# A skip term kept in PSUM, norms applied by ScalarE and a filler dealt out by list, in a Mamba decoder kernel

**Profile.** How to read it: one execution, slowest core, us unless ns; L and a number is a source line. 1 busy time by engine, 2 the same in 40 slices (tenths; PEclk the granted TensorE clock), 3 DMA queues, 4 the chain that set the end, 5 groups by cost and what they waited for, 6 DMA issues and landing times.

```text
span 3163.1 us, 34709 instructions
## 1 busy us (share of the span) xinstructions
PE 2777.4 (88%) x10928; PEld 1569.8 (50%) x10928; DVE 2691.1 (85%) x3630; ACT 1629.4 (52%) x2698; POOL 1850.6 (59%) x820
## 2 busy tenths in 40 slices
PE   8967889899978998998988788778887999999996
PEld 4434555455545555554555445444544555555553
DVE  2369999999999999999999999999974877877785
ACT  2346556465545646564555555446533555555553
POOL 1169778687857777785877688678841212221221
PEclk9988999999989999999999898888988999999998
DMA  5442333333242342424233231422202211111110
GB/s 170 131 106 75 100 94 102 118 106 107 89 139 80 102 131 78 126 82 142 80 102 103 63 108 61 128 88 74 67 14 87 73 60 60 53 60 60 60 54 26
DMA packets 132872, 281.27 MB, mean 89 GB/s; under 512 B 12528, under 2 KB 12656, under 8 KB 132224
## 3 DMA queue, kind: packets, MB, share of 16 engines
q1 hardware_dynamic: 132736, 279.59, 28.8%
HBM read 245.86 MB, written 33.69 MB: 88 GB/s over the span
## 4 chain that ended last, share of the span: by engine, by line
PE 49%; DVE 37%; issue 11%; ACT 1%; DMA 0%; POOL 0%; DVEq 0%; SPq 0%; POOLq 0%; ACTq 0%
DVE arena L1143 19%; PE banks L432 15%; DVE arena L1158 8%; PE banks L456 6%; PE banks L509 6%; PE banks L597 3%; PE banks L640 3%; PE banks L553 3%; PE banks L578 3%; PE banks L608 2%; PE banks L469 2%; PE banks L568 1%; DVE arena L1086 1%; DVE rbuf L1171 1%; DVE arena L1252 1%
## 5 line engine op out<-in xcount | busy, mean ns | idle before, releaser
L1056 POOL TENSOR_TENSOR arena<-arena 128x2048 f32<-128x2048 f32 x256 | 1162.8, 4543 | 97.2 <-PE banks L509 97.1
L1143 DVE TENSOR_TENSOR_SCAN arena<-banks,arena 128x512 f32<-128x512 f32 x1024 | 1190.0, 1202 | 9.5 <-POOL arena L1056 9.2
L908 ACT ACTIVATE banks<-arena,a_sb 128x508 f32<-128x508 f32 x1024 | 700.8, 684 | 924.7 <-DVE arena L1143 924.2
L432 PE MATMUL banks<-arena 128*128 128x512 f32 x2048 | 970.2, 613 | 12.3 <-DMA arena<-in_xT 8.1
L509 PE MATMUL banks<-ident,arena 128*128 128x128 f32 x4096 | 593.1, 290 | 214.4 <-DVE arena L1158 134.8
L509 PEld LDWEIGHTS banks<-ident,arena 128*128 128x128 f32 x4096 | 506.8, 149 | 496.5 <-issue 214.6
L1158 DVE SCALAR_TENSOR_TENSOR arena<-banks,cg,arena 128x512 f32<-128x512 f32 x720 | 509.9, 735 | 95.0 <-PE banks L509 94.2
L432 PEld LDWEIGHTS banks<-arena 128*128 128x128 f32 x2048 | 383.2, 199 | 383.0 <-issue 378.1
L1013 POOL TENSOR_TENSOR arena<-arena 128x512 f32<-128x512 f32 x240 | 305.3, 1272 | 395.9 <-ACT arena L761 392.6
L456 PE MATMUL banks<-arena 128*128 128x512 f32 x1024 | 493.7, 620 | 41.0 <-DVE arena L1134 19.7
L1067 POOL TENSOR_TENSOR arena<-arena 128x512 f32<-128x512 f32 x128 | 141.2, 1103 | 458.9 <-DVE arena L1309 458.9
(11 more groups left out here) (130 smaller groups left out, 2813.8 us busy)
## 6 DMA issues: line engine op xcount, KB each, us to landing
arena<-b_scratch SPq DMA_DIRECT2D x128, 512.0 KB, 5.0
arena<-in_WinX SPq DMA_DIRECT2D x128, 256.0 KB, 2.8
arena<-in_WinZ SPq DMA_DIRECT2D x128, 256.0 KB, 2.8
arena<-in_WoutT SPq DMA_DIRECT2D x32, 1024.0 KB, 5.8
u_scratch<-arena SPq DMA_DIRECT2D x64, 256.0 KB, 5.1
arena<-u_scratch SPq DMA_DIRECT2D x16, 1024.0 KB, 9.4
arena<-x_scratch SPq DMA_DIRECT2D x32, 512.0 KB, 3.5
arena<-in_xT SPq DMA_DIRECT2D x14, 1024.0 KB, 7.8
```

The source lines that it names most:

```text
L432: last = nc.tensor.matmul(home(kind, i), wr[w % 2][:, k, :], x[:, k, :], start=(k == 0), stop=(k == KC - 1))
L908: nc.scalar.activation(by_seq(bank(i % 2))[:, :, 1:SEQ], by_seq(dt[s % 2][:, i, :])[:, :, 1:SEQ], ACT.Exp, scale=a_sb[:, QD * q + i, n:n + ...
L1056: nc.gpsimd.tensor_tensor(hb[n % 4].rearrange("p (i t) -> p i t", i=QD), dtu, brep[n // 2 % 4][:, n % 2:n % 2 + 1, :].broadcast_to([P, QD, ...
L1143: nc.vector.tensor_tensor_scan(h, bank(i % 2), h, 0.0, ALU.mult, ALU.add)\
```

**Timings so far.**

- three runs: 3164.89, 3166.69, 3166.74 us; median 3166.69
- profiled execution: 3165.11 us, span 3163.1 us, granted TensorE clock 0.943
- TensorE matmul (PE): 2777.4 us busy, 88% of the span
- VectorE (DVE): 2691.1 us, 85%
- GpSimd (POOL): 1850.6 us, 59%
- ScalarE (ACT): 1629.4 us, 52%
- chain that ended last: PE 49%, DVE 37%, issue 11%, ACT 1%

**Reference program.**

```python
proj = hidden_states @ W_in.T
x, gate = (proj[..., :D_IN], proj[..., D_IN:])            # D_IN = 2048
...
x = silu(xc)                                              # xc: causal convolution of x, 4 taps
ssm = x @ W_x.T                                           # 96 columns
ts, Bm, Cm = (ssm[..., :R], ssm[..., R:R + N], ssm[..., R + N:])   # R = 64, N = 16
ts, Bm, Cm = rms_forward(ts), rms_forward(Bm), rms_forward(Cm)
dt = softplus(ts @ W_dt.T + b_dt)
# for each token:
state = state * exp(dt_t[..., None] * A) + (dt_t * u_t)[..., None] * B_t[:, None, :]
y = einsum('bdn,bn->bd', state, C_t)
...
y = y + x * D
y = y * silu(gate)
return y @ W_out.T
...
x = _layernorm(x + mixer(x))
x = _layernorm(x + attention(x, ctx)); x = _layernorm(x + experts(x))
```

**Modification.** The skip term is added in place into the PSUM bank of y; the gate product reads it from there, and the bank is freed only after that product. The square of the W_x product and its three norms, and the mixer's layer norm, are done by ScalarE instead of VectorE, with a small product of VectorE for the layer norm's shift. The W_x norms, their transposes and the copy of the rows come one state later. The filler's 100 matmuls are dealt into turns by a list instead of evenly.

```diff
...
 HALF = 512
 LN_EPS, RMS_EPS = 1e-5, 1e-6
 GATE_STEPS = 12
+PROJ = ((0, R), (R, R + N), (R + N, SS))
 OWN = GB - 1
 ONE = 1
 
...
 ORDER = ["Z0 X0 Z1 D0 X1 D1 Z2 D2 O0 O1 O2 O3 D3 X2 Z3 X3 O4 O5 O6 O7".split()] * (NQ - 1) + \
     ["Z0 X0 O0 O1 O2 O3 D0 Z1 D1 X1 D2 Z2 D3 X2 Z3 X3 O4 O5 O6 O7".split()]
 STEPS = {"Z": KC, "X": KC, "O": QD, "D": 1}
-PARTS = 2 * N
+SIZES = [5, 3, 2, 2] + [3, 3] + [3, 4] + [3, 3] * 2 + [3, 4] + [3, 3] + [3, 4] * 2 + [3, 3] + [2, 2] + [3, 3] * 2 + [3, 4] * 2
 SPACE = 100
-FREED = {"X": "conv_done", "Z": "z_exp", "O": "r_added", "D": "dt_ok", "Y": "fin1"}
+FREED = {"X": "conv_done", "Z": "z_exp", "O": "r_added", "D": "dt_ok", "Y": "fin"}
 
 
 def has_x(s):
...
         st1 = sb("st1", [P, GB, 2, 6])
         mv1 = sb("mv1", [P, GB, 2])
         ve1 = sb("ve1", [P, GB])
+        nm1 = sb("nm1", [P, GB])
         bov = sb("bov", [P, 2])
         upper = sb("upper", [P, NE, NE])
         lower = sb("lower", [P, NE, NE])
...
 
         def pe_rows(pe, g):
 
-            pe.wait_ge(S["ss_normed"], 3 * (g + 1))
+            pe.wait_ge(S["ss_normed"], 3 * GB * (g + 1))
             for b in range(GB):
                 last = nc.tensor.transpose(bank(2)[0:SS, b * P:(b + 1) * P], ssn[:, b, :], ident[:, :])
             last.then_inc(S["bt_mm"], 1)
 
         def pe_filler(pe, s, p):
-            lo, hi = SPACE * p // PARTS, SPACE * (p + 1) // PARTS
+            lo, hi = sum(SIZES[:p]), sum(SIZES[:p + 1])
             start = 0
             for name in ORDER[s % NQ]:
                 found = job(s, name)
...
                 pe.wait_ge(S["scan_ok"], QD * (U + 1))
                 if n == 2 and (has_x(s - 1) or s == 0):
                     pe.wait_ge(S["ss_added"], (LEAD + QD * s) // 2)
-                if n == 4 and q == NQ - 1 and s + 1 < NS:
+                if n == 5 and q == NQ - 1 and s + 1 < NS:
                     pe.wait_ge(S["bt_rows"], g + 2)
                 if n == 12 and has_x(s):
                     pe.wait_ge(S["ss_added"], (LEAD + QD * s) // 2 + 1)
...
                 if n == 1 and (has_x(s - 1) or s == 0):
                     pe.wait_ge(S["acc_ok"], OWN * (U + 1))
                     pe_ssm(pe, (LEAD + QD * s) // 2 - 1)
-                if n == 3 and q == NQ - 1 and s + 1 < NS:
+                if n == 4 and q == NQ - 1 and s + 1 < NS:
                     pe.wait_ge(S["acc_ok"], OWN * (U + 1))
                     pe_rows(pe, g + 1)
                 if n == 11 and has_x(s):
...
             act.wait_ge(S["dt_exp"], j + 1)
             nc.scalar.activation(d, d, ACT.Ln, bias=1.0).then_inc(S["dt_ln"], 1)
 
+        def act_ss_square(act, g):
+            act.wait_ge(S["ss_added"], DT // 2 * (g + 1))
+            after(act, "bt_mm", g)
+            after(act, "cg_ok", g)
+            nc.scalar.activation(ssn, ssacc, ACT.Square).then_inc(S["ss_square"], 1)
+
+        def act_ss_norm(act, g, j):
+            lo, hi = PROJ[j]
+            act.wait_ge(S["ss_rstd"], g + 1)
+            for b in range(GB):
+                nc.scalar.activation(ssn[:, b, lo:hi], ssacc[:, b, lo:hi], ACT.Copy, scale=ss3[:, j, b:b + 1])\
+                    .then_inc(S["ss_normed"], 1)
+
         def act_ss(act, g):
             act.wait_ge(S["ss_mean"], 2 * (g + 1))
             nc.scalar.activation(ss3[:, :, :], ss3[:, :, :], ACT.Ln).then_inc(S["ss_ln"], 1)
             act.wait_ge(S["ss_ln"], g + 1)
             nc.scalar.activation(ss3[:, :, :], ss3[:, :, :], ACT.Exp, scale=-0.5).then_inc(S["ss_rstd"], 1)
+
+        def act_ln_apply(act, g, t):
+            act.wait_ge(S["ln_shift"], g + 1)
+            nc.scalar.activation(rbuf[:, t, :], rbuf[:, t, :], ACT.Identity, bias=nm1[:, t:t + 1],
+                                 scale=ve1[:, t:t + 1]).then_inc(S["ln_ok"], 1)
 
         def act_part(act, s, n):
 
...
             if e == 16:
                 act_z_copy(act, Z)
             if e == 17:
+                if q == NQ - 1 and more:
+                    act_ss_square(act, g + 1)
                 act_z_exp(act, Z)
                 act_z_ln(act, Z)
             if e == 18:
                 act_z_sig(act, Z)
-                if q == NQ - 1 and more:
-                    act_ss(act, g + 1)
             if mine and e == 20:
                 act_base(act, X)
+            if q == 1 and g > 0 and e in (21, 22, 23, 27):
+                act_ln_apply(act, g - 1, (21, 22, 23, 27).index(e))
             if mine and e == 28:
                 act_x_exp(act, X)
             if mine and e == 30:
...
                     act_dt_exp(act, D + 3)
                     act_dt_ln(act, D + 3)
             else:
+                if more and e == 21:
+                    act_ss(act, g + 1)
+                    act_ss_norm(act, g + 1, 0)
+                if more and e == 22:
+                    act_ss_norm(act, g + 1, 1)
+                if more and e == 23:
+                    act_ss_norm(act, g + 1, 2)
                 if more and e == 32:
                     act_dt_abs(act, D)
                 if more and e == 33:
...
                 last = nc.vector.tensor_tensor(v, v, bank(2)[:, 0:GB * SS], ALU.add)
             last.then_inc(S["ss_added"], 1)
 
-        PROJ = ((0, R), (R, R + N), (R + N, SS))
-
         def dve_ss_stats(dve, g):
-            dve.wait_ge(S["ss_added"], DT // 2 * (g + 1))
-            after(dve, "bt_mm", g)
-            after(dve, "cg_ok", g)
-            nc.vector.tensor_tensor(ssn, ssacc, ssacc, ALU.mult).then_inc(S["ss_square"], 1)
             dve.wait_ge(S["ss_square"], g + 1)
             for j, (lo, hi) in enumerate(PROJ):
                 nc.vector.tensor_reduce(ss3[:, j, :], ssn[:, :, lo:hi], AX_X, ALU.add)\
...
                 .then_inc(S["ss_mean"], 1)
             nc.vector.tensor_scalar(ss3[:, 1:3, :], ss3[:, 1:3, :], 1.0 / N, RMS_EPS, ALU.mult, ALU.add)\
                 .then_inc(S["ss_mean"], 1)
-
-        def dve_ss_norm(dve, g):
-            dve.wait_ge(S["ss_rstd"], g + 1)
-            for j, (lo, hi) in enumerate(PROJ):
-                nc.vector.tensor_tensor(ssn[:, :, lo:hi], ssacc[:, :, lo:hi],
-                                        ss3[:, j, :][:, :, None].broadcast_to([P, GB, hi - lo]), ALU.mult)\
-                    .then_inc(S["ss_normed"], 1)
 
         def dve_rows(dve, g):
             dve.wait_ge(S["bt_mm"], g + 1)
...
             nc.vector.tensor_scalar(ve1[:, :], mv1[:, :, 1:2].rearrange("p a b -> p (a b)"), LN_EPS, None,
                                     ALU.add).then_inc(S["ln_eps"], 1)
 
-        def dve_ln_apply(dve, g):
+        def dve_ln_shift(dve, g):
             dve.wait_ge(S["ln_rstd"], g + 1)
-            for t in range(GB):
-                nc.vector.tensor_scalar(rbuf[:, t, :], rbuf[:, t, :], mv1[:, t, 0:1], ve1[:, t:t + 1],
-                                        ALU.subtract, ALU.mult).then_inc(S["ln_ok"], 1)
+            nc.vector.scalar_tensor_tensor(nm1[:, :], mv1[:, :, 0:1].rearrange("p a b -> p (a b)"), -1.0,
+                                           ve1[:, :], ALU.mult, ALU.mult).then_inc(S["ln_shift"], 1)
 
         def dve_between(dve, s, n):
 
...
                 dve_ln_stats(dve, g - 1)
             if n == 1 and (mined or s == 0):
                 dve_ss_add(dve, X // 2 - 1)
-            if n == 1 and late and more:
+            if n == 2 and late and more:
                 dve_ss_stats(dve, g + 1)
-            if n == 2 and late and more:
-                dve_ss_norm(dve, g + 1)
             if n == 2 and q == 1 and g > 0:
-                dve_ln_apply(dve, g - 1)
-            if n == 3 and late and more:
+                dve_ln_shift(dve, g - 1)
+            if n == 4 and late and more:
                 dve_rows(dve, g + 1)
             if n == 3 and mine:
                 dve_taps(dve, X)
...
             def skip(i):
                 dve.wait_ge(S["yt_mm"], QD * s + i + 1)
                 d = QD * (s % NQ) + i
-                nc.vector.scalar_tensor_tensor(yq[:, i, :], uq[s % 2][:, i, :], dsk[:, d:d + 1],
-                                               home("Y", QD * s + i), ALU.mult, ALU.add)\
+                y = home("Y", QD * s + i)
+                nc.vector.scalar_tensor_tensor(y, uq[s % 2][:, i, :], dsk[:, d:d + 1], y, ALU.mult, ALU.add)\
                     .then_inc(S["fin1"], 1)
 
             after(dve, "o_mm", 8 * s)
...
                     skip(i + 1)
                 dve.wait_ge(S["z_ok"], QD * s + i + 1)
                 dve.wait_ge(S["fin1"], QD * s + i + 1)
-                nc.vector.tensor_tensor(yq[:, i, :], yq[:, i, :], zs[:, i, :], ALU.mult)\
+                nc.vector.tensor_tensor(yq[:, i, :], home("Y", QD * s + i), zs[:, i, :], ALU.mult)\
                     .then_inc(S["fin"], 1)
 
         def dve_keys(dve, b, o):
...
                     act_x_ln(act, m - 1)
                     act_x_sig(act, m - 1)
                 if m == 17:
+                    act_ss_square(act, 0)
                     act_ss(act, 0)
+                    for j in range(3):
+                        act_ss_norm(act, 0, j)
```

(7 more changed lines are left out.)

**Predicted.** The selective-scan stage was taken to bound the kernel, its chain of waits changing between VectorE and TensorE. 87 us from VectorE's pieces plus 8 from the filler, less a fifth, leaves 76: 3166.7 - 76 = about 3090 us, range 3060 to 3126.

**Outcome.** The kernel now needs 2.3% less time.

The changed kernel takes 3092.44 us (median of 4 runs, 3090.85 to 3095.74) against 3166.28 us (4 runs) of the kernel before, measured beside it: ratio 0.9774, 95% interval 0.9762 to 0.9786, so about 2.3% or 74 us faster. The profiled execution has a span of 3093.7 us and a granted TensorE clock of 0.950, where it was 3163.1 us and 0.943. It is the slowest of the four runs after, so that the two spans differ by 69.4 us only.

The account below looks back on a forecast made before the run.

Parts of the forecast that it names:

- The gate product gives 33 us, if a PSUM operand ends the stretching: Selective-scan stage: a PSUM operand cuts the 64 gate products from 1195 to 680 ns each, saving 33 us.
- It ends when GpSimd's product has ended: At 1020.87 us a gate product lasts 3.06 us, ending when GpSimd's 4.54 us product has ended; the next takes 0.68.
- Layer norm, square and W_x norms give 23 + 31 us: Work leaving VectorE: layer norm 23 us without the last group, square and W_x norms 31 us without the first group.
- ScalarE has the room: ScalarE, busy 52% of the span, can take over products of about 1 us each.
- The filler's list gives 8 us: Two more filler matmuls at a quarter's start, fewer beside the W_x product: 0.5 us in each of 16 quarters, 8 us.
- A fifth of the gain goes to TensorE: TensorE has only 180 us idle in the stretch from 1200 us, so a fifth of the 95 us is lost there.
- TensorE may be granted less clock: Strongest counter-case: clock 0.05 below 0.91 adds about 100 us in the stage, for about 3190 us; chance of slower 0.03.
- the sum of 76 us: Whole-kernel gain forecast: 95 us from VectorE's pieces and the filler, less a fifth to TensorE, leaves 76 us.

**Why the prediction was right, and where a step of it failed.**

The forecast was 3090 us (3060 to 3126), the measured time 3092.4 us. The main cause is the one it named: VectorE instructions with all their tensors in SBUF were held up until GpSimd's long product had ended, and they lay on the chain of waits. The change gave one of them, the gate product, an operand in PSUM (the skip term stays there) and handed the others, the layer norm, the square and the norms of the W_x product, to ScalarE. With the skip term in PSUM alone the kernel took 3134.5 us against 3163.7, with the norms on ScalarE alone 3116.0 us; both together without the new order of TensorE's filler (its list) took 3091.4 us against 3160.8, a ratio of 0.9775 where the whole change has 0.9774.

- **"The gate product gives 33 us, if a PSUM operand ends the stretching": right.** Its line fell from 75.3 to 42.4 us of busy time, the longest of the 64 from 3.52 to 0.69 us, and alone this gave 29.2 us.
- **"It ends when GpSimd's product has ended": right, and tested on the cause's side.** With GpSimd's 128x2048 product issued as four of 128x512, and VectorE's program untouched, the longest square fell from 4.20 to 0.96 us and the longest layer norm from 4.99 to 1.75, and the kernel took 3133.7 us against 3163.7. The Trainium skill, page "SBUF — State Buffer", section "SBUF: two separate sides", says that VectorE and GpSimd contend for one port pair by an exclusive lock and not by sharing bandwidth, held for the whole instruction by the one that starts first. By that rule, the trace agrees for the product of before, which ended 0.55 us after GpSimd's in all 15 quarters where they met. In the run with four pieces six gate products stayed held over two more pieces behind the one that was running, 3.3 to 3.9 us in all where one piece takes about 1.3 us: there the measurement adds that the end of one instruction does not always let VectorE in.
- **"Layer norm, square and W_x norms give 23 + 31 us": right for the quarters, a little large in all.** Alone they gave 47.7 us. The quarters with the layer norm became 8.4 us shorter with the norms alone (150.8 to 142.4), those with the W_x norms 7.6 (142.0 to 134.4). Not all of it is the wait for GpSimd: at the durations that they have when nothing holds them (0.81 us for a layer norm, 0.78 for a square, 0.2 to 0.5 for a W_x norm) they would take about 20 of their 59.7 us, an estimate, and that work left VectorE as well. In the quarters with the W_x norms the whole change took 12.6 us of work from VectorE (139.38 to 126.77) but 8.5 us of time: there part of it turned into waiting.
- **"ScalarE has the room": right in the quarters, wrong behind them.** It took on 28.4 us of work, VectorE's idle time ahead of the scans stayed below 12 us (9.5 with the norms alone, 11.4 after), and ScalarE's own idle time ahead of the exponentials fell from 924.7 to 822.5 us. But the sum counted the last group's layer norm as nothing, and on ScalarE it cost time: its four pieces of 4.63 us delay the first exponential of the attention, VectorE waits 3.2 us for that, and behind the last quarter the kernel with the norms alone needs 814.4 us where the kernel before needs 810.1. The Trainium skill, page "Perfetto Trace Analysis", section "Optimizing Scalar/DVE Operations", says that moving work to ScalarE can make sense when VectorE is saturated, and that moving it between VectorE and GpSimd might not help; the first half agrees with the 47.7 us, and no run here shows the second.
- **"The filler's list gives 8 us": wrong.** Alone it cost 10.3 us (3174.0 against 3163.7), and beside the other two parts it made no difference. The step took TensorE's wait at a quarter's start for time to be won. The list did shorten that wait, from 57.3 to 31.4 us over the kernel, but there the chain ran through VectorE, and VectorE then waited 4.8 us more for the W_x product, beside which the list puts fewer filler matmuls, and 4.4 us more for the transposed states. Beside the other two parts the list's first four turns are indeed worth 10 to 12 us (3102.3 us with them even, 3092.4 with the list), but its other turns cost as much (3091.4 with the whole filler even). Which of them, and why, stays open. The quarters that got longer had the same work of VectorE and often a lower granted clock (135.4 us at 0.97 with the first four turns even, 132.7 at 0.99 with the list); which of the two came first, no run here shows.
- **"A fifth of the gain goes to TensorE": too large, and in part in the wrong place.** The two parts that gave time were put at 87 us, and the kernel gained 74: 13 us were lost and not the 19 that the sum takes off. In the profile the fifteen quarters together became 78.9 us shorter (2029.7 to 1950.8), so about 8 of the 87 us went there; 6.9 us were lost behind the last quarter (810.1 to 817.0), of which the norms on ScalarE explain 4.3, and 2.6 ahead of the first gate product. Where the rest of these two comes from stays open.
- **"TensorE may be granted less clock": did not come.** The granted clock was 0.950 after and 0.943 before.

That the sum of 76 us came so near the 74 is luck in part: it held 8 us for the list that were not there, and took off 6 us too much. The forecast that the change is clearly faster, and the cause, do not hang on these two.

**What to carry to other kernels.**

Compare the mean of a VectorE line with its shortest instruction, at one fixed shape. Where they differ by a factor (1195 and 675 ns for the gate product; 3347 and 782 for the square, where the median of 4202 hides it), look in the timeline for a GpSimd instruction that ends just before the long ones do, and see whether they lie on the chain; then give the instruction a PSUM operand where the data already lie in PSUM, or hand it to ScalarE. Look at every place where the moved work runs: ScalarE took on the layer norm without delaying the scans inside the quarters, but behind the last of them the same norm held up its exponentials. Weigh a new order of TensorE's filler by running it alone: that it filled a wait of TensorE (57.3 to 31.4 us) saved nothing here, where the chain ran through VectorE.

**What the runs showed of the hardware.**

- One tensor operand in PSUM took the 128x512 product out of GpSimd's way: 0.69 us at the longest where 3.52 us occurred, with GpSimd running its 4.5 us product beside it. The skip term before, with one operand in PSUM, two in SBUF (one of them a column of 128x1) and its output in SBUF, was never held either: 0.73 to 0.75 us in all 64.
- The layer norm, with one tensor operand in SBUF and its output there too, was held as well, up to 4.99 us against 0.81 in the median. It is not only products of two tensors that wait.
- A held product of 128x512 ended 0.55 us after GpSimd's instruction, in 15 of 15 quarters, where it takes 0.68 us when nothing holds it.
- Splitting GpSimd's product into four shortens what VectorE waits, but not always: in 6 of the 15 quarters where they met the first gate product waited through several pieces issued back to back (3.3 to 3.9 us), in the others it got in between (about 1.04 us in eight, 1.50 in one), and the piece of GpSimd behind it took 1.72 us instead of about 1.28. It cost GpSimd 1972.3 us of busy time instead of 1850.6, and still the kernel gained 30 us.
